# A decoder kernel on one core: the attention of batch 0 in the slot order of the later batches, and new places for VectorE's threshold search

**Profile.** The page is one execution under the profiler, slowest core; times in us unless marked ns, Lnnn a source line. Parts: engine busy times, 40 slices in busy tenths (PEclk is TensorE's granted clock), DMA queues, the critical chain, the costliest instruction groups (busy, mean ns, idle before and its releaser), DMA issues.

```text
span 1897.4 us, 22229 instructions
## 1 busy us (share of the span) xinstructions
PE 1774.1 (93%) x7392; PEld 1289.8 (68%) x7392; DVE 1333.3 (70%) x2654; ACT 976.4 (51%) x1958; POOL 677.0 (36%) x468
## 2 busy tenths in 40 slices
PE   8987988898989999999999999999999999999798
PEld 3433465676756677777767877777767877777576
DVE  7998887878777659788786588878876264453522
ACT  5656365656654455566544465556552353453322
POOL 3667434535463524234222223324312221221122
PEclk9998999999999899999999999999999999999899
DMA  7767544254374673524254543551434544142341
GB/s 298 280 214 280 205 155 172 76 191 159 102 284 154 239 250 111 172 89 128 106 222 156 210 140 83 178 163 57 170 143 168 194 139 155 60 140 91 131 150 50
DMA packets 110706, 306.71 MB, mean 162 GB/s; under 512 B 5488, under 2 KB 79600, under 8 KB 95232
## 3 DMA queue, kind: packets, MB, share of 16 engines
q1 hardware_dynamic: 108000, 286.36, 42.8%
q10 hardware_dynamic: 2592, 18.93, 2.7%
HBM read 230.82 MB, written 74.45 MB: 161 GB/s over the span
## 4 chain that ended last, share of the span: by engine, by line
PE 52%; DVE 20%; ACT 9%; DVEq 9%; POOL 5%; issue 3%; DMA 1%; ACTq 1%; POOLq 0%; SPq 0%
PE ps L1562 11%; PE ps L1564 10%; PE ps L1563 10%; PE ps L1636 5%; PE ps L1675 5%; DVEq L111 3%; PE ps L1543 3%; DVE m L108 2%; DVE qk L1070 2%; PE ps L1554 2%; POOL sh L571 2%; ACT signs L776 2%; DVE wkv L1184 2%; DVE PrPT L1094 2%; DVEq L1065 1%
## 5 line engine op out<-in xcount | busy, mean ns | idle before, releaser
L571 POOL TENSOR_TENSOR sh<-sh,rope 128x512 f32<-128x512 f32 x128 | 176.5, 1379 | 442.5 <-ACT sh L815 328.9
L1562 PE MATMUL ps<-xh,w 128*128 128x512 f32 x768 | 312.0, 406 | 5.3 <-ACT rc L978 2.7
L1564 PE MATMUL ps<-xh,w 128*128 128x512 f32 x768 | 300.8, 392 | 0.0
L1563 PE MATMUL ps<-xl,w 128*128 128x512 f32 x768 | 300.2, 391 | 0.0
L824 ACT ACTIVATE PrPT<-ps,nmax 128x128 f32<-128x128 f32 (+3 forms) x256 | 132.2, 526 | 123.7 <-DVE nmax L1086 122.9
L776 ACT ACTIVATE signs<-tk,cand,sgn 128x512 bf16<-128x512 f32 x186 | 150.2, 810 | 80.8 <-DVE cand L1125 62.8
L1562 PE MATMUL ps<-w,oh 128*128 128x512 f32 x448 | 182.9, 408 | 5.4 <-POOL ol L592 3.7
L1636 PE MATMUL ps<-qk 128*128 128x128 f32 (+3 forms) x512 | 171.2, 455 | 7.8 <-DVE qk L1070 7.8
L1564 PE MATMUL ps<-w,ol 128*128 128x512 f32 x448 | 175.3, 391 | 0.0
L1563 PE MATMUL ps<-w,oh 128*128 128x512 f32 x448 | 175.1, 391 | 0.0
L1675 PE MATMUL ps<-PrPT,Vg 128*128 128x256 f32 (+3 forms) x512 | 160.0, 458 | 13.3 <-ACT PrPT L835 13.3
(11 more groups left out here) (200 smaller groups left out, 3674.4 us busy)
## 6 DMA issues: line engine op xcount, KB each, us to landing
w<-w_scratch SPq DMA_DIRECT2D x60, 2048.0 KB, 8.0
w_scratch<-w SPq DMA_DIRECT2D x18, 2048.0 KB, 10.4
w<-w_scratch SPq DMA_DIRECT2D x72, 512.0 KB, 7.0
ws<-in_wset SPq DMA_DIRECT2D x36, 512.0 KB, 5.8
kvr_scratch<-h SPq DMA_DIRECT2D x48, 256.0 KB, 5.9
w_scratch<-w ACTq DMA_DIRECT2D x6, 2048.0 KB, 12.6
wkv<-kvr_scratch SPq DMA_DIRECT2D x16, 768.0 KB, 4.9
qk<-in_wset ACTq DMA_DIRECT2D x10, 512.0 KB, 6.3
```

What stands on the lines that cost most here:

```text
L571: tt(sh[:, a, :], sh[:, a, :], rope[:, 1, :], ALU.mult).then_inc(s_rs, 1)
L1562: mm(dst, ah, bh, start=start, stop=False, skip_group_check=True)
L1563: mm(dst, ah, bl, start=False, stop=False, skip_group_check=True)
L1564: ins = mm(dst, al, bh, start=False, stop=stop, skip_group_check=True)
```

**Old kernel.**

| | us |
|---|---|
| median of 3 runs (lowest, highest) | 1901.49 (1896.28, 1901.66) |
| the profiled execution: its time, its span | 1899.29, 1897.4 |
| PE busy | 1774.1 (93%) |
| DVE busy | 1333.3 (70%) |
| ACT busy | 976.4 (51%) |
| POOL busy | 677.0 (36%) |
| attention of batch 0 (four groups) | about 255 to 590 of the span |
| attention of batches 1, 2, 3 | about 680 to 985, 1085 to 1405, 1500 to 1785 |

**Computes.**

```python
# attention of the last layer, H, HD = 16, 128, s = 512
q = q * cos + _rotate_half(q) * sin
k = k * cos + _rotate_half(k) * sin
scores = jnp.einsum('bhqd,bhkd->bhqk', q, k) / math.sqrt(HD)
scores = jnp.where(causal[None, None], scores, jnp.finfo(jnp.float32).min)
probs = jax.nn.softmax(scores.astype(jnp.float32), axis=-1).astype(q.dtype)
out = jnp.einsum('bhqk,bhkd->bhqd', probs, v)
out = out.transpose(0, 2, 1, 3).reshape(b, s, H * HD)
return out @ wo + bo
...
# threshold of the adjacency: the 153rd largest of each row of 512
topk_vals = jax.lax.top_k(sim, k)[0]
threshold = topk_vals[:, :, -1:]
sparse_mask = (sim >= threshold).astype(sim.dtype)
...
# recurrence of the mixer, one step
mfo = jnp.maximum(mx, kt + tf)
out = (e1 * num + e2 * vt) / (e1 * den + e2)
```

**Modification.** Batch 0 now runs the same slot code as the later batches, on all four compute engines, but no group of it runs over into the next: at the start of each of its groups heads 0 and 1 are projected anew, and heads 2 and 3 two heads ahead. The copies of the transposes and the parts of the values product take the order of the later batches. The weights of the next group are split in the slots: the high half at the end of slots 0 to 2 and after the last head, the low half one slot later. Rounds of the search, halvings, the recurrence and, in all batches, the normalisation of the batch before (`moments`, `normed_to`, `root`) get other places; the number of rounds and halvings stays.

```diff
@@ counts, rounds
     if b == 0:
-        return (("start", "keys", "scored0", "weighed0", "weighed1", "weighed2", "scored3", "again", "out"),
-                ("start", "keys", "scored0", "weighed1", "weighed2", "scored3", "again", "out"),
-                ("start", "keys", "scored0", "weighed1", "weighed2", "scored3", "again", "out"),
-                ("start", "keys", "scored0", "weighed0", "scored3", "again", "out"))[g]
+        return ("start", "keys", "values0", "values1", "slot1", "slot3", "out0", "out1")
...
     if b == 0:
-        return 1, (1, 1, 1, 0), (1, 1, 1, 2), 1
-    return ((1, (1, 0, 0, 0), (0, 0, 0, 2), 0), (2, (1, 1, 0, 0), (0, 0, 0, 5), 0), (2, (1, 1, 0, 0), (0, 0, 0, 5), 0),
-            (2, (1, 1, 1, 1), (0, 0, 0, 4), 0))[g]
+        return 3, (1, 1, 0, 0), (0, 0, 2, 3), 0
+    return ((0, (1, 1, 0, 1), (0, 0, 0, 1), 0), (3, (1, 1, 0, 1), (0, 0, 0, 3), 0), (3, (1, 1, 0, 1), (0, 0, 0, 3), 0),
+            (3, (1, 1, 0, 1), (0, 0, 0, 4), 0))[g]
...
+def runs_over(b, g):
+    return b > 0 and g < NG - 1
+def begins(b, g):
+    return b == 0 or g == 0
@@ GpSimd
-                if g == 0:
+                if begins(b, g):
                     sines(4 * G, 0)
                     sines(4 * G, 1)
+                    if b > 0:
+                        root(("out", b - 1))
                     sines(4 * G + 1, 0)
                     sines(4 * G + 1, 1)
-                    root(("out", b - 1))
...
-                    if m + 2 < HEADS:
+                    if hh < 2 or over:
                         sines(n + 2, 0)
-                    if more and hh == 1:
+                    if b == 0 and hh > 0 and n0 + hh - 2 not in AHEAD:
+                        weight_lo(n0 + hh - 2)
+                    if more and hh == (1 if b > 0 else 2):
                         sum_products(4 * b + 4 + g)
...
                 head_lo(4 * G + 3, 3)
+                if b == 0 and n0 + 2 not in AHEAD:
+                    weight_lo(n0 + 2)
@@ ScalarE
-                for i, part in enumerate("CBA" if n < HEADS else "ABC"):
+                for i, part in enumerate("ABC"):
...
-                    if m + 2 < HEADS:
+                    if hh < 2 or over:
                         swapped(G2, g2, h2, 0)
                     pt_out(n)
-                    if m + 2 < HEADS:
+                    if hh < 2 or over:
                         swapped(G2, g2, h2, 1)
+                    if b == 0 and hh < 3 and n0 + hh - 1 not in AHEAD:
+                        weight_hi(n0 + hh - 1)
...
                 ot_out(4 * G + 3, g, 3)
+                if b == 0 and n0 + 2 not in AHEAD:
+                    weight_hi(n0 + 2)
@@ VectorE
+                if "start" in at:
+                    decide(k)
                 if more:
                     exponents(4 * k + g)
-                if g == 0:
+                if begins(b, g):
                     for hh in range(2):
                         rotate(G, g, hh, 0)
                         rotate(G, g, hh, 1)
-                    moments(h)
+                        if hh == 0 and "keys" in at:
+                            decide(k)
+                        if hh == 0 and b > 0:
+                            moments(h)
+                    if b > 0:
+                        normed_to(("out", b - 1), h, fo).then_inc(s_fin, 1)
                 search(k, START)
...
+                    if hh < 3:
+                        search(k, AFTER[hh])
-                    if more and hh == 2:
+                    if more and hh == (2 if b > 0 else 3):
                         inverse(4 * k + g)
@@ TensorE: batch 0's own order goes, its groups call slots_of_group(b, g)
-                    G = b * NG + g
-                    project_qk(b, g, 0)
-                    project_qk(b, g, 1)
-                    for hh in range(GH):
-                        n = 4 * G + hh
-                        scores(n, hh)
-                        if hh == 0:
-                            values(b, g)
-                        elif hh < 3:
-                            project_qk(b, g, hh + 1)
-                        else:
-                            ready(b, g, 3)
-                            pe.wait_ge(s_rope, 8 * G + 10)
-                            pe.wait_ge(s_Os, n + 1)
-                            project_out((0, 1), range(TC))
-                            pe.wait_ge(s_Os, n + 2)
-                            project_out((2,), (0, 1))
-                        transpose_probs(n)
-                        weigh_values(G, n, hh)
-                    project_out((2,), (2, 3))
-                    last_head_out(G)
+                    slots_of_group(b, g)
```

More of the change, by code:

```diff
@@ L610, in slots_of_group @@
             def slots_of_group(b, g, more):
-                G = b * NG + g
-                if g == 0:
+                G, over = b * NG + g, runs_over(b, g)
+                n0 = 4 * g + 4
+                if begins(b, g):
                     sines(4 * G, 0)
                     sines(4 * G, 1)
+                    if b > 0:
+                        root(("out", b - 1))
                     sines(4 * G + 1, 0)
                     sines(4 * G + 1, 1)
-                    root(("out", b - 1))
                 if more:
@@ L641, in _ @@
                 for g in range(NG):
[L642 to L672, removed]
+                    slots_of_group(b, g, more)
                 root(("h", b))
@@ L859, in values_out @@
                     nc.scalar.copy(Vg[:, t, :], ps[:, PJ + t, :]).then_inc(s_Ve, 1)
-                if g == 0:
+                if "start" in at:
+                    count(b + 1)
+                if begins(b, g):
                     for hh in range(2):
@@ L863, in slots_of_group @@
                         if more and hh == 0:
-                            exponentials(4 * b + 4)
+                            exponentials(4 * b + 4 + g)
                         swapped(G, g, hh, 1)
+                        if hh == 0 and "keys" in at:
+                            count(b + 1)
                 values_out(0)
@@ L869, in slots_of_group @@
                 values_out(1)
-                if more and g > 0:
+                if more and not begins(b, g):
                     exponentials(4 * b + 4 + g)
+                if "values1" in at:
+                    count(b + 1)
                 values_out(2)
                 for hh in range(GH):
-                    m, n = 4 * g + hh, 4 * G + hh
+                    n = 4 * G + hh
                     G2, g2, h2 = (G, g, hh + 2) if hh < 2 else (G + 1, g + 1, hh - 2)
@@ L894, in slots_of_group @@
                     count(b + 1)
+                if b == 0 and g == NG - 1:
+                    act.wait_ge(s_O, 4 * G + 8)
+                    weight_hi(n0 + 3)
             act.wait_ge(s_omm, 1)
@@ L1222, in slots_of_group @@
             def slots_of_group(b, g, more):
-                G, k = b * NG + g, b + 1
+                G, k, over = b * NG + g, b + 1, runs_over(b, g)
                 START, BEFORE, AFTER, _ = rounds(b, g)
                 at = counts(b, g)
+                if "start" in at:
+                    decide(k)
                 if more:
                     exponents(4 * k + g)
-                if g == 0:
+                if begins(b, g):
                     for hh in range(2):
@@ L1232, in slots_of_group @@
                         rotate(G, g, hh, 1)
-                    moments(h)
+                        if hh == 0 and "keys" in at:
+                            decide(k)
[3 more added lines that the diff above has]
+                        normed_to(("out", b - 1), h, fo).then_inc(s_fin, 1)
                 search(k, START)
-                if "values0" in at:
-                    decide(k)
+                for i in range(2):
+                    if f"values{i}" in at:
+                        decide(k)
                 for hh in range(GH):
-                    m, n = 4 * g + hh, 4 * G + hh
+                    n = 4 * G + hh
                     G1, g1, h1 = (G, g, hh + 1) if hh < 3 else (G + 1, g + 1, 0)
                     G2, g2, h2 = (G, g, hh + 2) if hh < 2 else (G + 1, g + 1, hh - 2)
-                    keys = hh > 0 and m + 1 < HEADS
+                    keys = 0 < hh < 3 or hh == 3 and over
                     maxima(n)
@@ L1254, in slots_of_group @@
                         decide(k)
-                    if g == 0 and hh == 1:
-                        normed_to(("out", b - 1), h, fo).then_inc(s_fin, 1)
                     if more and hh == 0:
                         sums(4 * k + g)
-                    if more and hh == 2:
+                    if hh < 3:
+                        search(k, AFTER[hh])
+                    if more and hh == (2 if b > 0 else 3):
                         inverse(4 * k + g)
-                    if more and hh == 3 and g > 0:
+                    if more and hh == 3 and (b == 0 or g > 0):
                         gated(4 * k + g)
-                if g == 0:
-                    with_bias()
-                if g < NG - 1:
```

(88 more changed lines are left out.)

15 lines of the change are left out of this document (3 added, 12 removed).

**Estimate beforehand.** TensorE was taken to bound batch 0's attention. Savings of 22 us there and 4 us in later batches, 26 us off 1901.5, less 1 us for VectorE, gave 1876 us, 8 in 10 between 1863 and 1892 us.

**After the run.** Run time went up by 1.0%.

| | before | changed |
|---|---|---|
| median us (lowest, highest) | 1899.08 (1896.28, 1901.66) | 1917.49 (1916.14, 1921.64) |
| profiled execution: its time, its span | 1899.29, 1897.4 | 1916.14, 1914.3 |
| PE, DVE busy us | 1774.1, 1333.3 | 1780.1, 1338.0 |

The kernel became slower: ratio 1.0105, 95% interval 1.0086 to 1.0124, about 18 us. I had forecast 1876 us.

The account below looks back on a forecast made before the run.

Parts of the forecast that it names:

- the waits that would be left in batch 0: TensorE's waits in batch 0's attention under the new order: 12 us left of 34.4, so 22 us saved.
- 10 for the probabilities: Wait ahead of the transposes in batch 0: about 2.5 us for each of four groups, between batch 3's 1.1 and batch 1's 5.8.
- 2 for the k weights: In batch 0 the k weights, now split after the last head, may add 2 us of waits.
- The residual sum I put at nothing: Batch 1 showed 6.0 us of waits for the residual sum; the 12 us left in batch 0 held no term for it.
- a group's thin end: Last two heads of a batch 0 group: only a piece of the output projection between scores and transposes, four times.
- the fuller VectorE: A charge of 1 us on the whole time for VectorE's fuller list.
- the waits for ScalarE's copies: Batch 0, ahead of the values product: 13.3 us of TensorE waiting for copies of the transposes, expected to go.
- the rotated keys: Batch 0, ahead of the scores: 7.8 us of TensorE waiting for rotated keys, expected to go.
- the later batches would gain: Batches 1 and 2: fewer rounds after the last head, none ahead of head 2; 4 us counted in all.
- The rival that I named: Batch 0: VectorE late in every slot, 40 us of waits for 34.4, about 1907 us; slower was given 0.05.

**Why the prediction was wrong: VectorE, and in the last group ScalarE, came late in batch 0.**

The forecast was 1876 us, 25 us faster; the kernel took 1917.5 against 1899.1 us, 18 us slower.

- **The main cause.** In batch 0's attention TensorE's idle time went from 35.6 to 51.0 us and its busy time for the same matmuls from 286.4 to 294.0 us. In the first three groups VectorE was late ahead of the third head (TensorE waited 4.3 to 4.4 us for its probabilities each time) and at the group's end (5.3 us each time for the residual sum). GpSimd's passes that split a matrix of weights, some 5 us long, were put beside just that work: an addition of 0.69 us took 2.85 us there, a step of 0.16 us took 1.9 to 2.4 us. With the passes cut short the changed kernel took 1897.9 us, 21.5 us less set against the runs of before beside it; the same cut in the kernel before took 8 us. The difference, 13.5 us (8 to 19 by the intervals), is what the new places of the passes cost, about half of the 25 us lost in batch 0 (the 18 us of the whole kernel and the 7 us that its later batches gain). In the changed kernel with short passes one matrix's pass had been left whole, in the first group: TensorE's wait there stayed at 4.25 us, while in the second and third groups it fell from 4.4 and 4.3 to 1.2 and 1.1 us.
- **The second cause.** After a group's last head VectorE had a reciprocal of 3.35 us, three rounds and two halvings ahead of the residual sum, which the next group needs; before, VectorE waited there 6.5 us for TensorE. With the two halvings left out the kernel took 1910.1 against 1901.0 us, 9 us less of a loss. With the rounds alone cut short it gained nothing (1916.9 us): the halvings' trips to ScalarE and back set that stretch, not the sum of the work. The two causes overlap, as GpSimd's pass stretched a halving there too; both eased, rounds included, the kernel took 1891.3 against 1901.0 us, 28 us less.
- **A third place, in the last group.** Of the 26.7 us for the probabilities, 6.3 and 4.6 us lie ahead of the last group's last two heads, and there VectorE had its maxima ready and waited itself 3.5 and 6.5 us for ScalarE's exponentials. These stood behind ScalarE's copies of weights, which waited for their loads, 17.1 us in the stage against none before. With GpSimd's passes short the two waits were still 4.3 and 1.9 us. What this place costs in time was not measured by a run of its own.
- **The step that failed: the waits that would be left in batch 0.** I put them at 12 us: 10 for the probabilities, read from later batches in the same order, and 2 for the k weights. They were 49.6 us: 26.7 for the probabilities, 15.8 for the residual sum, 7.1 for the load of the mixer's output weights. The later batches split no weights, and they have six halvings in a group where batch 0 has eight; their waits could not be carried over. The residual sum I put at nothing in batch 0 without a reason, though the same rows of batch 1 showed 6.0 us for it, up to 2.4 us at an edge of a group. And 3.6 of batch 1's 5.8 us for the probabilities stood behind a normalisation of 4.8 us, not behind a group's thin end. I charged 1 us for the fuller VectorE; its busy time alone grew by about 8 us, and the place of the growth counted for more than its sum.
- **What was right.** That the waits for ScalarE's copies (13.3 us) and for the rotated keys (7.8 us) would go: both are gone from batch 0. That the later batches would gain: changed alone they made the kernel 7 us faster (1892.2 against 1899.4), where I had counted 4; 13 us came off two waits and 8.6 us were added at the starts of the two batches, where VectorE's moments now stand ahead of the second head's rotation.
- **The rival that I named** was VectorE late in its slots, priced at 1907 us and given a chance of 0.05. It had the engine right, but not the places and the size: it expected waits of up to 3.6 us ahead of ten or twelve heads, 40 us in all. The waits for the probabilities were six, of 2.9 to 6.3 us, and it counted neither the residual sum, nor the load, nor the clock, nor GpSimd's passes. The Trainium skill, "GPSIMD Engine Reference", section "Specifications", says that GpSimd shares its SBUF interfaces with VectorE, with contention for instructions of VectorE that have two SBUF inputs or run in a two-port mode. The trace agrees: the addition and the step, with two inputs in SBUF, were stretched, while a MAX8 with one input took its usual 0.68 us beside a pass at 407 us. One input is no guarantee: two scalings of the probabilities, with one each, took 2.59 us together instead of 0.82 beside GpSimd's shorter passes, and whether these run in a two-port mode is not shown by the trace.
- **The clock.** 20.5 us of this stage stood at the lower level before and 54.7 us in the changed kernel. There each of the eleven stretches at that level begins inside one of TensorE's eleven longest waits (2.0 to 7.1 us) or less than 1 us behind it; matmuls that start 0.23 us apart were 0.43 us apart. The size has chance in it: the kernel with only the later batches changed, whose batch 0 is that of before, had 10.2 us at the lower level, and its stage was 4.7 us shorter. So the 7.6 us of added busy time are uncertain by some 5 us; set against that execution (280.9 us) they would be 13 us. The Trainium skill, "TensorE: Matmul & The Clock Gate", section "HAM oscillation — how this bites in real kernels", tells of a kernel that falls to the lower clock again at each wait for data; here the long waits were for probabilities, a residual sum and a load.
- **The load.** It stood in its queue behind the store of weights that were now split a slot later, and was issued at 575.7 instead of 548.4 us. Put ahead of it, the 7.1 us wait went, but 5.7 us of waits for VectorE's normalisation took its place, and the time stayed at 1917.2 us.
- **Open.** With late VectorE eased, 22.6 us of waits for the probabilities and the load's 5.2 us were left, and the kernel was still 15 us above the forecast. Of the 22.6 us, 5.8 are the last group's, behind ScalarE's loads; how much of the rest is the thin cover at the end of a group that does not run over was not separated, and a place for the passes that keeps all work and the order by slots was not tried. How much the halvings would save in the kernel before is not known either, so the 28 us are no price of the change.

**What to carry to other kernels.**

When an order of work is taken over from one stage to another, the waits that it leaves there hold only for that stage's side work: list what the other engines do beside each path-setting instruction, and look for long two-input passes of GpSimd next to VectorE's additions, and for copies that wait for a load ahead of path-setting work in the same list. An engine's list ahead of a hand-over is to be priced as a chain of trips, since leaving out the work between two trips may gain nothing. A wait on TensorE can cost more than its length: behind the long ones the matmuls here started 0.43 us apart instead of 0.23.

**What the runs showed of the hardware that I had not expected.**

A VectorE instruction on 2 columns can take 2.4 us instead of 0.16 us: beside a GpSimd pass of 128x1024 it seems to be held until one of the pass's two instructions (2.3 to 2.8 us each) is over. In batch 0, VectorE's instructions that overlapped such passes were stretched by 25.0 us in all in the changed kernel and by 11.1 us in the kernel before, each against the usual time of its own kind; most of the passes themselves were as long in both (2.3 to 2.8 us an instruction, four of the twenty 3.3 us in the kernel before). Beside GpSimd's shorter passes it was the other way round, some 16 us in the changed kernel and 24 us in the kernel before. So the sum of the stretching grew by less than 10 us, and what made it dear was that it fell on work for which TensorE waits.

The time at the lower clock in the same stage of the same code differed by 10 us between two executions (20.5 and 10.2 us), and the stage's length by 4.7 us.
